# First block turned in strips, modulation rows weighed on GpSimd, dt tile in two passes

**Trace summary.** How to read it: one execution, slowest core, us unless ns; L and a number is a source line. 1 busy time by engine, 2 the same in 40 slices (tenths; PEclk the granted TensorE clock), 3 DMA queues, 4 the chain that set the end, 5 groups by cost and what they waited for, 6 DMA issues and landing times. The chain is left out here.

```text
span 1093.1 us, 14934 instructions
## 1 busy us (share of the span) xinstructions
PE 1034.3 (95%) x4886; PEld 815.2 (75%) x4886; DVE 736.1 (67%) x1138; ACT 437.0 (40%) x804; POOL 131.2 (12%) x181
## 2 busy tenths in 40 slices
PE   5999999999799999999768999999999999999998
PEld 2767788887476777667557888888888888888886
DVE  3882949586478777877545757476674758757466
ACT  3442434365467667666332312333232322322221
POOL 1100040000232443344200000000000000000000
PEclk9999999999799999999879999999999999999999
DMA  5763254314334433443760203011252400202001
GB/s 174 240 190 92 66 150 140 106 39 126 139 107 164 161 122 125 163 149 104 248 221 20 78 0 115 0 53 62 77 192 77 174 18 22 93 0 96 0 1 78
DMA packets 74495, 114.26 MB, mean 105 GB/s; under 512 B 5088, under 2 KB 46048, under 8 KB 74464
## 3 DMA queue, kind: packets, MB, share of 16 engines
q1 hardware_dynamic: 65632, 87.66, 24.6%
q0 software_dynamic: 8832, 26.22, 7.2%
HBM read 78.20 MB, written 35.65 MB: 104 GB/s over the span
## 5 line engine op out<-in xcount | busy, mean ns | idle before, releaser
L79 PE MATMUL ps<-gT_h,gu_h 128*128 128x512 f32 x512 | 201.0, 393 | 10.3 <-DVE gu_l L1474 6.8
L80 PE MATMUL ps<-gT_l,gu_h 128*128 128x512 f32 x512 | 200.9, 392 | 0.0
L81 PE MATMUL ps<-gT_h,gu_l 128*128 128x512 f32 x512 | 200.6, 392 | 0.0
L1542 DVE TENSOR_TENSOR hid<-sg,ps 128x512 f32<-128x512 f32 x64 | 43.8, 686 | 144.7 <-PE ps L81 96.2
L79 PE MATMUL ps<-hT_h,win_h 128*128 128x512 f32 (+1 forms) x304 | 124.1, 408 | 3.6 <-DVE hT_l L211 2.9
L80 PE MATMUL ps<-hT_l,win_h 128*128 128x512 f32 (+1 forms) x304 | 121.5, 400 | 0.0
L79 PEld LDWEIGHTS ps<-gT_h,gu_h 128*128 128x128 f32 x512 | 97.1, 190 | 31.4 <-issue 7.1
L81 PE MATMUL ps<-hT_h,win_l 128*128 128x512 f32 (+1 forms) x304 | 120.2, 395 | 0.0
L81 PEld LDWEIGHTS ps<-gT_h,gu_l 128*128 128x128 f32 x512 | 97.1, 190 | 20.4
L80 PEld LDWEIGHTS ps<-gT_l,gu_h 128*128 128x128 f32 x512 | 97.0, 189 | 20.1
L1460 ACT ACTIVATE hs_h<-hid 128x512 fp32r<-128x512 f32 x64 | 39.6, 630 | 169.1 <-DVE hid L1519 92.9
(11 more groups left out here) (188 smaller groups left out, 1758.3 us busy)
## 6 DMA issues: line engine op xcount, KB each, us to landing
xz_scratch<-stage SPq DMA_DIRECT2D x72, 256.0 KB, 2.3
ffn_raw<-w_gu SPq DMA_DIRECT2D x32, 512.0 KB, 3.2
xz<-xz_scratch SPq DMA_DIRECT2D x16, 640.0 KB, 4.6
xz<-xz_scratch SPq DMA_DIRECT2D x16, 512.0 KB, 3.6
ffn_raw<-w_down SPq DMA_DIRECT2D x16, 512.0 KB, 4.1
win_raw<-w_in SPq DMA_DIRECT2D x8, 580.0 KB, 4.9
xblk<-x POOLq DMA_DIRECT2D x4, 1024.0 KB, 7.7
wm<-w_mod POOLq DMA_DIRECT2D x4, 1024.0 KB, 6.2
```

Of the source, the lines that this page charges most:

```text
L79: pe.matmul(out, lh, rh, start=(start and i == 0), stop=False)
L80: pe.matmul(out, lh, rl, start=False, stop=False)
L81: last = pe.matmul(out, ll, rh, start=False, stop=(stop and i == n - 1))
L1542: dve.tensor_tensor(hid[:, j, :], sg[:, j % 2, :], up_bank[j % 2], ALU.mult)\
```

**Timings so far.**

- median of three runs: 1095.72 us (1095.33 to 1097.12)
- profiled execution: its own time: 1094.71 us
- profiled execution: span: 1093.1 us
- TensorE matmul busy: 1034.3 us, 95%
- VectorE / ScalarE / GpSimd busy: 736.1 / 437.0 / 131.2 us
- TensorE busy in 0 to 5, 5 to 10, 10 to 15, 15 to 20, 20 to 25, 25 to 30 us: 0, 2.37, 5.00, 4.22, 2.08, 2.29 us
- granted clock in 15 to 20, 20 to 25, 25 to 30, 30 to 35, 35 to 40 us: 1.00, 0.74, 0.50, 0.74, 1.00
- TensorE busy in 50 to 60, 60 to 80, 80 to 100 us: 9.26, 18.92, 19.65 us

**Task.**

```python
mod = (_silu(c) @ wmod).reshape(1, 6, 1, 512)          # wmod: 512 x 3072
sa, ca, ga, sb, cb, gb = mod rows 0 to 5
ga, gb = sign(g) * maximum(abs(g), 0.25) for each gate
h = layernorm(x) * (1 + ca) + sa
x = x + ga * mamba2(h)       # zxbcdt = h @ in_proj_w.T, 2320 columns: z 1024, xBC 1280, dt 16
h = layernorm(x) * (1 + cb) + sb
x = x + gb * ffn(h)          # silu(h @ w_gate) * (h @ w_up), 2 of 4 kept, @ w_down
```

**Patch.** The first block is turned in strips. Its four normalised tiles are transposed into four banks, each of which holds one channel tile of all 512 tokens, so that ScalarE modulates a strip of 512 with one instruction and VectorE splits it; the first projection waits strip by strip. x is loaded in two halves ahead of the modulation weights. Rows 0 and 1 are made as four partial products on 32 partitions each, and their columns by a product with 1/32, which sums over the partitions. The weights of the four later rows are multiplied by the vector and added down to one 128x512 tile on GpSimd; TensorE sums that tile over the partitions, for rows 2 and 5 by a matrix of ones, and for rows 3 and 4 directly into columns, with one moving column per channel tile. The dt tile's stationary weights now hold the low parts of the 16 dt columns beside the high ones, so that it takes two passes in place of three, in every block, and VectorE adds two parts after the turning. The low parts of the last 16 columns are no longer kept apart.

```diff
+LATER_ROWS = (2, 5, 3, 4)
+REPEATS = 32
...
+def kept(i):
+
+    lo = WORDER[i] * WP
+    return slice(lo, min(lo + WP, DIN - NH))
...
-        win_l = sb("win_l", [P, KT, DIN], F32R)
+        win_h = sb("win_h", [P, KT, DIN + NH], F32R)
+        win_l = sb("win_l", [P, KT, DIN - NH], F32R)
...
-        cwide = over("cwide", [P, KT, P], tables_at + 2 * KT * WP * 4)
+        cwide = over("cwide", [P, KT, REPEATS], tables_at + 2 * KT * WP * 4)
+        share = sb("share", [P, 1])
...
+        strip_bank = [ps[:, 0, :], ps[:, 1, :], ps[:, 4, :], ps[:, 5, :]]
...
+        first_rows = [ps[:, 7, :], ps[:, 3, :]]
+        first_cols = [ps[:, 6, 0:KT], ps[:, 2, 0:KT]]
+        later_cols = [ps[:, 7, 0:KT], ps[:, 7, KT:2 * KT]]
...
+                for half in range(2):
+                    rows = slice(half * TT // 2, (half + 1) * TT // 2)
+                    sp.dma_start(xblk[:, rows, :], x[rows, :, :].rearrange("t p d -> p t d"))\
+                      .then_inc(sem(f"first_x_loaded{half}"), 16)
                 for r in range(2):
                     sp.dma_start(wm[:, r, :, :], w_mod[:, :, r * D:(r + 1) * D]).then_inc(sem(f"wm_loaded{r}"), 16)
+                for i in range(2):
+                    sp.dma_start(raw[:, i, :, :], w_in[:, :, piece(i)]).then_inc(sem(f"win_loaded{i}"), 16)
...
+                pool.memset(share[:, :], 1.0 / REPEATS)
...
+                def load_wm(k):
+
+                    pool.wait_ge(sem("mod_product"), k + 1)
+                    row = LATER_ROWS[k]
+                    pool.dma_start(wm[:, k % 2, :, :], w_mod[:, :, row * D:(row + 1) * D])\
+                        .then_inc(sem(f"wm_later{k % 2}"), 16)
+
+                def weigh_row(k):
+
+                    part = wm[:, k % 2, :, :]
+                    pool.wait_ge(sem(f"wm_later{k % 2}"), 16 * (k // 2) + 16)
+                    pool.tensor_tensor(part, part, csilu[:, :].unsqueeze(2).broadcast_to([P, KT, D]), ALU.mult)\
+                        .then_inc(sem("row_step"), 1)
+                    pool.wait_ge(sem("row_step"), 2 * k + 1)
+                    pool.tensor_tensor(part[:, 0:2, :], part[:, 0:2, :], part[:, 2:4, :], ALU.add)\
+                        .then_inc(sem("row_step"), 1)
+                    pool.wait_ge(sem("row_step"), 2 * k + 2)
+                    pool.tensor_tensor(part[:, 0, :], part[:, 0, :], part[:, 1, :], ALU.add)\
+                        .then_inc(sem("row_weighed"), 1)
...
-                load_x(0)
                 inverse_deviation(pool, sem, "p", 0, mv, rstd, neghalf, eps)
                 load_x(1)
+                pool.wait_ge(sem("win_low"), 1)
+                load_wm(0)
+                load_wm(1)
                 inverse_deviation(pool, sem, "p", 1, mv, rstd, neghalf, eps)
-                pool.wait_ge(sem("win_low"), NWP - 2)
+                weigh_row(0)
+                weigh_row(1)
                 load_wm(2)
                 load_wm(3)
-                load_wm(4)
-                load_wm(5)
+                weigh_row(2)
+                weigh_row(3)
...
+                dve.tensor_copy(cwide[:, :, :], csilu[:, :].unsqueeze(2).broadcast_to([P, KT, REPEATS]))\
...
+                    rows = dt[:, bass.ds(b * TT, TT), :] if not isinstance(b, int) else dt[:, b * TT:(b + 1) * TT, :]
+                    turned = dt_bank.rearrange("p (t c) -> p t c", t=TT)
+                    dve.tensor_tensor(rows, turned[:, :, P - 2 * NH:P - NH], dtb[:, :].unsqueeze(1).broadcast_to([P, TT, NH]),
+                                      ALU.add).then_inc(sem("dt_biased"), 1)
+                    dve.wait_ge(sem("dt_biased"), b + 1)
+                    dve.tensor_tensor(rows, rows, turned[:, :, P - NH:P], ALU.add).then_inc(sem("dt_kept"), 1)
...
-                    cols = piece(i)
-                    dve.tensor_tensor(win_l[:, :, cols], raw[:, i % 2, :, :], win_h[:, :, cols], ALU.subtract)\
+                    cols = kept(i)
+                    if i == 0:
+                        dve.tensor_tensor(win_h[:, :, DIN:DIN + NH], raw[:, 0, :, WP - NH:WP],
+                                          win_h[:, :, DIN - NH:DIN], ALU.subtract)
+                    dve.tensor_tensor(win_l[:, :, cols], raw[:, i % 2, :, 0:cols.stop - cols.start], win_h[:, :, cols],
+                                      ALU.subtract)\
                        .then_inc(sem("win_low"), 1)
...
+                def split_strip(kt):
+
+                    split_tile(dve, sem, "p", kt, hT[:, kt % 2, :],
+                               hT_h[:, 0, kt, :].rearrange("p (k t) -> p k t", k=KT),
+                               hT_l[:, 0, kt, :].rearrange("p (k t) -> p k t", k=KT))
...
                 statistics(0)
+                for i in range(TT):
+                    normalise(0, i)
                 keep_columns(0, 0)
-                normalise(0, 0)
                 keep_columns(1, 1)
-                normalise(0, 1)
-                for i in range(TT):
-                    split(0, i, 0)
-                    if i + 2 < TT:
-                        normalise(0, i + 2)
-                    if i == 1:
-                        split_weights(0)
+                split_weights(0)
+                for kt in range(KT):
+                    split_strip(kt)
                 for i in range(1, TT):
                     split_weights(i)
                 dve.wait_ge(sem("params_loaded"), 7 * 16)
                 block_body(0, True, 1)
+                dve.wait_ge(sem("mod_row"), 4)
+                set_gate(modrow[:, 2, :])
+                set_gate(modrow[:, 5, :])
                 keep_columns(2, 3)
...
-                            if j in (10, 12, 16, 18):
-                                keep_row(2 + (10, 12, 16, 18).index(j))
+                            if j in (7, 10):
+                                keep_row(LATER_ROWS[(7, 10).index(j)])
...
                 keep_row(1)
+                round_weights(0)
                 act.wait_ge(sem("mod_column"), 2)
-                for i in range(TT):
-                    modulate(0, i)
-                    if i == 1:
-                        round_weights(0)
+                act.wait_ge(sem("p_xn_turned"), TT + 2)
+                for kt in range(KT):
+                    act.wait_ge(sem("p_h_split"), kt + 1)
+                    act.activation(hT[:, kt % 2, :], strip_bank[kt], ACT.Identity, bias=modcol[:, 0, kt:kt + 1],
+                                   scale=modcol[:, 1, kt:kt + 1]).then_inc(sem("p_modulated"), 1)
                 for i in range(1, TT):
                     round_weights(i)
...
+                def first_row(r):
+
+                    pe.wait_ge(sem(f"wm_loaded{r}"), 16)
+                    for kt in range(KT):
+                        last = pe.matmul(first_rows[r][kt * REPEATS:(kt + 1) * REPEATS, :], cwide[:, kt, :],
+                                         wm[:, r, kt, :], start=True, stop=True)
+                    last.then_inc(sem("mod_product"), 1)
+
+                def first_columns(r):
+
+                    pe.wait_ge(sem("mod_row"), r + 1)
+                    for kt in range(KT):
+                        last = pe.matmul(first_cols[r][:, kt:kt + 1], modrow[:, r, kt * P:(kt + 1) * P], share[:, :],
+                                         start=True, stop=True)
+                    last.then_inc(sem("mod_turned"), 1)
+
+                def later_row(k):
+
+                    pe.wait_ge(sem("row_weighed"), k + 1)
+                    pe.wait_ge(sem("mod_row"), k + 2 if k < 2 else 4)
+                    part = wm[:, k % 2, 0, :]
+                    if k < 2:
+                        pe.matmul(mod_bank, ones[:, :], part, start=True, stop=True).then_inc(sem("mod_product"), 1)
                     else:
-                        pe.wait_ge(sem(f"wm_later{r % 2}"), 16 * (r // 2))
+                        for kt in range(KT):
+                            last = pe.matmul(later_cols[k - 2][:, kt:kt + 1], part[:, kt * P:(kt + 1) * P],
+                                             ones[:, 0:1], start=True, stop=True)
+                        last.then_inc(sem("mod_product"), 1)
+
+                def turn_first(i):
+
+                    pe.wait_ge(sem("p_xn_ready"), i + 2)
                     for kt in range(KT):
-                        last = pe.matmul(bank, cwide[:, kt, :], wm[:, r % 2, kt, :], start=(kt == 0),
-                                         stop=(kt == KT - 1))
-                    last.then_inc(sem("mod_product"), 1)
-
-                def turn_row(n, row):
-                    pe.wait_ge(sem("mod_row"), row + 1)
-                    if n >= 1:
-                        pe.wait_ge(sem("mod_column"), n)
-                    for kt in range(KT):
-                        last = pe.transpose(dt_bank[:, kt * P:(kt + 1) * P], modrow[:, row, kt * P:(kt + 1) * P],
+                        last = pe.transpose(strip_bank[kt][:, i * P:(i + 1) * P], xn[:, i % 2, kt * P:(kt + 1) * P],
                                             ident[:, :])
```

(81 more changed lines are left out.)

**After the run.** New time over old: 1.0078, so slower.

The changed kernel took 1104.81 us (1103.83 to 1105.75, four runs) against 1095.9 us before in the same comparison, a ratio of 1.0078 with a 95% interval of 1.0066 to 1.009. It is slower by about 9 us, where 20 us less had been forecast. The profiled execution took 1105.75 us, its span 1104.1 us. TensorE's busy time fell from 1034.3 to 1027.5 us, but VectorE's rose from 736.1 to 762.8 us and GpSimd's from 131.2 to 161.8 us.

What follows compares the result with a forecast made beforehand. TensorE, 95% busy over the span, was taken as the bound. Savings of 5 us (start), 11 (rows), 1.5 (turnings) and 2.8 (dt tile) were summed to 20 us, giving 1075 us, range 1069 to 1083 us.

Steps and rivals of the forecast that it cites:

- GpSimd takes on the weighing: Later modulation rows, first block: 6.6 us per row on GpSimd fits between TensorE's requests, about 8 us apart; last may cost 1 us.
- GpSimd's slower case, 1100 us: First block: GpSimd's 26 us of passes slow VectorE's convolutions and arrive late; 25 us lost against 20 gained; slower: chance 0.03.
- The start, 5 us: Kernel start: first matmul near 21.4, tile after dt 6.6 us earlier, counted as 5 us because part may run at half clock.
- The rows on TensorE, 11 us: First block: four modulation rows at 3.6 us each become two at 0.9 and two at about 0.8 us, saving 11 us.
- 1.5 us for the turnings: First block: the two turnings of rows, 0.63 us plus waits, save 1.5 us on TensorE.
- The dt tile, 2.8 us over three blocks: Blocks 1 to 3: the dt tile loses four matmuls of 0.23 us each, 2.8 us together.

**Why the prediction was wrong.**

The main cause of the 9 us: GpSimd's arithmetic on the later modulation rows, 32.0 us of it in the first block, holds up VectorE's steps beside it, which became 25.4 us longer; VectorE frees the weight pieces, feeds ScalarE's queue and normalises the next tiles, so TensorE waited 20.5 us and then ran at half clock for a while after each wait. Arithmetic of the same amount on a spare tile that nothing depends on, added to a kernel that has the rows on TensorE, cost 24.3 us. The changed kernel with memsets in place of the arithmetic (they write a constant and read nothing) took 1081.62 us where it took 1104.81 us with it. With the weighing as the only part of the change the kernel took 1112.3 us, 15.9 us over the kernel before.

- **"GpSimd takes on the weighing ... which fits between the points at which TensorE asks for the rows".** This step failed. It asked only whether GpSimd has the time. It does: no wait of TensorE in the first block is for GpSimd. What it left out is what GpSimd does to VectorE, which was busy 9.75 and 9.72 of 10 us from 40 to 60 us before the change and had no room for a delay. The Trainium skill, "SBUF — State Buffer", section "Who interferes with whom", says that GpSimd shares its ports with VectorE's second pair, that a VectorE instruction with two SBUF inputs contends with a GpSimd instruction that reads SBUF and not with one that only writes it, and that VectorE's 2-port modes, which one-input instructions such as `tensor_scalar` can enter, contend with GpSimd. The traces don't show ports or modes, but the lengths agree: the two-operand convolution steps averaged 1163 ns in the changed kernel and 752 ns beside memsets on a spare tile, undisturbed 752 ns too; the one-operand steps 839 and 701 ns, against 542 ns undisturbed.

  The trace before had the sign, in GpSimd's smallest step (128x4 elements). Alone it takes 0.20 us; beside a VectorE subtraction with two SBUF operands it takes 1.23 us and ends with it:

```profile
14.61 0.20 POOL L174 TENSOR_TENSOR rstd<-mv,eps 128x4 f32<-128x4 f32 x1 [11.38 <-DVE mv L166]
...
39.37 1.35 DVE L430 TENSOR_TENSOR win_l<-win_raw,win_h 128x1160 fp32r<-128x1160 f32 x1
39.54 1.23 POOL L174 TENSOR_TENSOR rstd<-mv,eps 128x4 f32<-128x4 f32 x1 [14.75 <-DVE mv L166]
```

- **The price of GpSimd's slower case, 1100 us, called unlikely.** The way was named (GpSimd's passes slow VectorE, and TensorE waits), and its loss was put at 25 us; it was about 28 (20.5 us of waits and 7.4 us at half clock). What was wrong was a chance of 3% for it. The rows used to price GpSimd's work came from the scan stage, where VectorE's steps beside it take one of their operands from PSUM: in the trace after, the step that adds the residual took its usual 0.75 us at 431.25 us, beside a GpSimd multiply that ran from 431.35 us for 1.89 us. That GpSimd doesn't disturb such steps says nothing of convolutions whose operands both lie in SBUF.

- **The start, 5 us.** Right in size: the tile after dt began 6.8 us earlier (26.04 against 32.83 us), of which 1.8 us went into nine matmuls at half clock (nine spacings of 0.43 in place of 0.23 us). The first projection at 21.32 us, forecast near 21.4, was partly luck. The forecast added its terms to a row that comes in at 17.7 us, 1 us for the columns, 0.6, 1.36 and 1.1 us, and these make 21.8. In the trace the row came in at 16.9 us, the first strip then waited until 19.1 us for the last tile's turning, and the low weights (1.29 us) were made beside the strip.

- **The rows on TensorE, 11 us and 1.5 us for the turnings.** Nearly right: 14.5 us became 4.4 us, 10.1 us less, and the two turnings (0.6 us each) went. The gain is real, as the 1081.62 us with memsets show, but it was taken on an engine that then had to wait.

- **The dt tile, 2.8 us over three blocks.** Right in kind. The third block took 54.20 us in place of 54.98, from one dt tile's copy to the next, 0.78 us where 0.93 was forecast.

The sum by the traces, up to the copy of the second block's dt tile: 5.0 us for the start, 10.1 for the rows, about 1.6 for the turnings and their waits, and 0.9 for that dt tile make 17.6 us gained. Against it stand 20.5 us of waits, less the 1.8 us of waits for ScalarE that the kernel before has there too, and about 37 matmuls after them at 0.43 in place of 0.23 us, 7.4 us: 26.1 us lost. That gives 8.5 us later; the traces have 116.20 against 105.69 us, 10.5 us later. The difference of 2 us isn't accounted for one by one.

With the rows back on TensorE and the rest of the change kept, the kernel took 1090.89 us, 5.5 us under the kernel before; with the weighing as the only part of the change it took 1112.3 us. So strips, loads and the two-pass dt tile are good for 5.5 to 7.5 us (7.8 were forecast), and the weighing on GpSimd costs 14 to 16 us net.

The forecast also missed the first steps of the scan, which took the changed kernel 2.6 us longer, from its first matmul to its first output projection (284.08 to 313.86 us, before 276.30 to 303.51 us). The first 1.0 us of it is there by the transposes of 302.75 us, mostly a longer wait for a load (1.7 us in place of 0.8). The other 1.6 us is clock: TensorE waits 3.0 us for VectorE's state in both kernels, and runs on at a granted clock of 1.00 before, but at 0.50 from 304 to 306 us in the changed kernel.

```profile
294.02 1.09 PE L1248 MATMUL ps<-ident,xz 128*128 128x128 f32 x8 [2.98 <-DVE state L1052]
```

```profile
302.75 1.69 PE L1322 MATMUL ps<-ident,xz 128*128 128x128 f32 x8 [2.98 <-DVE state L1126]
```

The kernel with the rows on TensorE has 1.8 us of this, and the one with the weighing as the only change has 1.8 us too, so neither the weighing nor the strips are needed for it. Why the clock fell after this wait in some kernels and not in others stays open.

**What to carry to other kernels.**

Before work is moved to an idle GpSimd, look at what VectorE does in the same stretch: if it is near 100% busy there with instructions that read SBUF, with two operands above all, GpSimd arithmetic is paid for in VectorE's time (here 0.8 us for each microsecond of it). A mean per instruction that grows while the operation and its shape stay the same is the mark of such a hold-up; busy time alone hides it. And time saved on the busiest engine counts only as long as the engines that feed it keep their pace.

**What the runs showed of the hardware.**

GpSimd and VectorE slow each other. In 32.0 us of GpSimd's two-operand arithmetic VectorE lost 25.4 us, and GpSimd's additions of 1024 elements took 2.85 us on average over the four rows (2.67, 3.35, 2.69 and 2.67 us), where its multiplies of that size in the scan took 1.89 us. The delay of a single step is about the length of the other engine's instruction: the longest convolution step took 4.20 us in place of 0.75, beside a multiply of 3.8 us.

GpSimd memsets hold up only VectorE's one-operand steps. Beside memsets on a spare tile the longest convolution step with one operand took 1.25 us in place of 0.54; in the changed kernel with memsets a cast took 1.96 us in place of 0.42. The two-operand steps stayed at 752 ns in both.

A row made as four float32 products on 32 partitions each takes under a third of one made on all 128: 1.06 us, where a row on 128 partitions takes 3.59 us, both with single matmuls of about 0.6 us. The changed kernel with memsets shows it in its second row:

```profile
13.91 1.06 PE L744 MATMUL ps<-wm,cwide 128*32 128x512 f32 x8
```

In the changed kernel itself the single matmuls of rows 0 and 1 took 1.03 us and more, and each row 1.93 us or 1.94 us, though the profile lists a granted clock of 1.00 there:

```profile
10.52 1.94 PE L748 MATMUL ps<-wm,cwide 128*32 128x512 f32 x8 [10.52 <-DMA wm<-w_mod]
12.39 1.97 PE L777 MATMUL ps<-ident,xn 128*128 128x128 f32 x8
14.29 1.93 PE L748 MATMUL ps<-wm,cwide 128*32 128x512 f32 x8
```

The granted clock falls behind such waits. In 80 to 100 us, with one wait of 7.4 us and one of 2.2 us shortly before, it was 0.66 in the changed kernel and 1.00 before, and the first twelve matmuls after the wait ran at the lower of the two levels, 1.2 GHz, 0.43 us apart.
